# A state-space block with a ternary feed-forward on eight cores: buffers of the front re-divided, the seam between two matmul stages reordered, the last tile finished by banks

## The chip, the cores and the metric

The kernel runs on the 8 cores of one Trainium2 chip. Each core takes one of the 8 sequences of the batch and all the weights; nothing passes between cores. The time is device microseconds of the slowest core. TensorE multiplies, VectorE and ScalarE do element-wise work, POOL (GpSimd) some of it too, and SyncE only issues DMAs; ScalarE and POOL issue some as well. Each engine works through its own queue in the order in which the program wrote it, and waits on semaphores at the places written there.

## The reference

Two residual blocks with a layernorm behind each, for x of shape (8, 2048, 2048):

```python
def _selective_scan_ffn(x, Wi, Wo, A_log, Wb, Wc, Wdt, b_dt, Wg):
    z = x @ Wi.T;  gate = silu(x @ Wg.T)          # 128 channels
    dt = softplus(z @ Wdt.T + b_dt)
    # 16 states per channel: state = (1 + dt*A)*state + dt*z*B;  y = sum(state*C)
    return (y * gate) @ Wo.T
x = layernorm(x + _selective_scan_ffn(x, ...))
# feed-forward, ternary weights, activations rounded to 8 bits by row
h = x * rsqrt(mean(x*x) + EPS) * w_norm
value, gate = split(act_quant(h) @ weight_quant(w_gv).T)      # 2 x 8192
out = act_quant(value * silu(gate)) @ weight_quant(w_out).T
x = layernorm(x + out)
```

`weight_quant` scales by the mean of |w| over the whole matrix, so the matrix has to be read once before its first ternary value is known.

## The kernel before, in words

Per core there are 2048 tokens of 2048 features. The program has three stages.

**The front.** The scan runs in 64 steps: four quarters of 512 tokens, 16 states each. In a step POOL makes the decay row (`ak`, L338), VectorE runs the scan and two multiplications (L361, L356, L367), TensorE broadcasts B and C and sums over states. Beside the steps 16 token tiles of x (128 tokens, 1 MB, `res<-xn`) are normalised, in pairs, eight steps a pair (`tiles`): VectorE adds the scan's output (`add_res`, L421), ScalarE squares (L427), VectorE forms statistics (L446, L455, L468), ScalarE takes two square roots (`roots`, L433), rounds (L482), and issues the load of the x tile that will take the buffer just read (`xload`, L405). With three x buffers that is tile i+3. In the same loop the whole gate and value matrix (128 tiles of 1 MB, `wgvt`) streams through a ring of five 1 MB buffers; SyncE issues a load when the buffer's last reader is done (`ring_load`, L163), and ScalarE takes the sum of |w| (`abs_act`, L255), one tile a step and two in every fourth; from step 72 on VectorE takes some too (L267). x's columns for the scan (`xq`, 16 tiles) and the small weights pass through the same ring. At the end of a quarter VectorE makes y (`y_out`, L385), and POOL stores it (L389).

**The large stage** (L863) is the product with the gate and value matrix, ternary, by a Strassen-Winograd scheme of seven products per set; 128 sets alternate gate and value. u = value * silu(gate) goes to memory (`u_sp`). Meanwhile `w_out` is made ternary on ScalarE and stored (`qo_sp`).

**The seam.** The last stage needs u scaled by a factor per token, which is broadcast along rows by TensorE (`stage_rows`, L1007), copied by ScalarE (`c1b`) and multiplied into y by VectorE (`ring<-Ta,pvg`, L1016). SyncE loads y, Wo, the ternary `w_out` in 16 pieces of 1 MB (`load_qo`, L1044) and u in pieces of 0.5 MB (`load_u`, L1036); VectorE scales and rounds each u piece (`quant`, L1055 and L1057). u has three buffers.

**The last stage** (L1082): 16 token tiles, 256 matmuls of 128x512 over the hidden axis and four for the scan's output, into four banks in turn; then `finish`: eviction and residual (L1098), square (L1102), mean and variance, root, normalisation (L1115), and one store of 1 MB from POOL (L1118).

## Time and profile before

| | us |
|---|---|
| median of 3 runs | 3073.52 |
| lowest of them | 3071.57 |
| the profiled execution's own time | 3068.76 |
| its span on the slowest core (core 5) | 3067.2 |
| spans of the eight cores | 3057.2 to 3067.2 |
| TensorE busy | 2700.4 (88%) |
| VectorE busy | 1916.4 (62%) |
| ScalarE busy | 1634.5 (53%) |
| POOL busy | 531.4 (17%) |

Times in the rows count from the first instruction of the core. The DMA share is the mean busy share of the core's 16 DMA engines; the clock is the one granted to TensorE, as a share of 2.4 GHz (0.5 is 1.2 GHz). "A <- B" in a wait says that A sat idle until B was done.

### The profile page before, as it was taken

The numbers are of one execution on the slowest core, as the hardware profiler recorded it, in microseconds if no ns is written. First come the engines' busy times: TensorE is split into PE (matmuls) and PEld (weight loads), VectorE is DVE, ScalarE is ACT, GpSimd is POOL, SyncE is SP. The second block draws the span as 40 slices with busy tenths as digits, with TensorE's granted clock in tenths as the row PEclk, the third lists the DMA queues.
The fourth block names the chain that finished last, engine by engine and source line by source line (L and its number), as shares of the span: only waits on it lengthen the run. The fifth ranks groups of instructions, "written<-read, shape, count | busy, mean of one in ns | idle before, by whom it ended". The sixth has DMA issues, their size and how long they took to land.

```text
span 3067.2 us, 36752 instructions; the slowest of 8 cores (3057.2 to 3067.2 us)
## 1 busy us (share of the span) xinstructions
PE 2700.4 (88%) x12080; PEld 1200.8 (39%) x12080; DVE 1916.4 (62%) x2003; ACT 1634.5 (53%) x1956; POOL 531.4 (17%) x365
## 2 busy tenths in 40 slices
PE   3555521799999999999999999999999999999998
PEld 1112210344444444444444444444444444444443
DVE  3688876778777777867687777776552332423421
ACT  2677764676766776778888888886010100101000
POOL 1321100323232222322232222220000000000000
PEclk9777755899999999999999999999999999999999
DMA  9999989777777777769889998987862342332420
GB/s 317 331 313 333 292 293 345 236 218 210 224 213 219 220 219 213 221 193 235 235 237 232 225 234 230 243 232 218 280 206 83 115 133 83 125 123 83 155 72 28
DMA packets 264524, 645.28 MB, mean 210 GB/s; under 512 B 17872, under 2 KB 165376, under 8 KB 239120
## 3 DMA queue, kind: packets, MB, share of 16 engines
q1 hardware_dynamic: 172944, 522.77, 57.8%
q10 hardware_dynamic: 88320, 100.68, 10.7%
q0 software_dynamic: 3072, 19.49, 1.6%
q8 instruction: 98, 1.61, 0.2%
q14 instruction: 90, 0.74, 0.1%
HBM read 540.63 MB, written 102.24 MB: 210 GB/s over the span
## 4 chain that ended last, share of the span: by engine, by line
PE 59%; DMA 14%; DVE 10%; issue 7%; ACT 6%; POOL 1%; SPq 1%; ACTq 1%; DVEq 0%; POOLq 0%
PE pvg L863 31%; PE pvg L1082 28%; DMA ring<-wgvt 6%; DMA ringb<-wgvt 3%; DVE wop L768 2%; DMA res<-xn 2%; ACT ring L797 2%; DVE ub L903 1%; POOL ring L754 1%; DMA ring<-u_sp 1%; DVE sg L898 1%; DMA ringb<-xq 1%; ACT sn L878 1%; DMA ring<-xq 1%; DVE res L459 1%
## 5 line engine op out<-in xcount | busy, mean ns | idle before, releaser
L863 PE MATMUL pvg<-q,wop 128*128 128x512 f16 x4096 | 950.0, 380 | 6.3 <-ACT wop L758 3.5
L754 POOL TENSOR_SCALAR ring<-ring,wsc 128x1024 f32<-128x1024 f32 x254 | 437.3, 1725 | 1243.6 <-DMA ring<-wgvt 1091.9
L863 PEld LDWEIGHTS pvg<-q,wop 128*128 128x128 fp8e4 x4096 | 400.8, 98 | 494.4 <-issue 16.7
L878 ACT COPY sn<-pvg 128x512 f32<-128x512 f32 x512 | 294.3, 582 | 286.7 <-PE pvg L863 250.5
L1082 PE MATMUL pvg<-qob,Tb 128*128 128x512 fp8e4 x2048 | 444.8, 379 | 0.1
L1102 ACT ACTIVATE pvg<-Ta 128x2048 f32<-128x2048 f32 x16 | 30.1, 1883 | 774.2 <-DVE Ta L1098 722.5
L863 PE MATMUL pvg<-Ta,wop 128*128 128x512 f16 x1536 | 362.8, 379 | 10.1 <-ACT sn L878 6.2
L863 PE MATMUL pvg<-Tb,wop 128*128 128x512 f16 x1536 | 364.5, 380 | 3.8 <-ACT sn L878 3.8
L1098 DVE SCALAR_TENSOR_TENSOR Ta<-pvg,c2c,Ta 128x2048 f32<-128x2048 f32 x16 | 37.6, 2351 | 438.0 <-PE pvg L1082 438.0
L1082 PEld LDWEIGHTS pvg<-qob,Tb 128*128 128x128 bf16 x2048 | 200.0, 98 | 242.6 <-issue 1.1
L898 DVE TENSOR_TENSOR sg<-pvg,sn 128x1024 f32<-128x1024 f32 x128 | 156.7, 1224 | 177.6 <-PE pvg L863 121.4
L903 DVE TENSOR_TENSOR ub<-pvg,sn 128x1024 f32<-128x1024 f32 x128 | 156.2, 1220 | 139.4 <-ACT sn L878 76.5
L758 ACT ACTIVATE wop<-ring,magn 128x1024 fp8e4<-128x1024 f32 x192 | 220.5, 1149 | 24.6 <-POOL ring L754 14.8
L1082 PE MATMUL pvg<-q,Ta 128*128 128x512 fp8e4 x1024 | 225.1, 382 | 5.7 <-DVE Ta L1057 5.7
L863 PEld LDWEIGHTS pvg<-Ta,wop 128*128 128x128 fp8e4 x1536 | 148.9, 98 | 195.8 <-issue 19.1
L768 DVE TENSOR_TENSOR wop<-wop 128x1024 fp8e4<-128x1024 fp8e4 x128 | 215.6, 1684 | 14.0 <-DVE wop L768 0.9
L863 PEld LDWEIGHTS pvg<-Tb,wop 128*128 128x128 fp8e4 x1536 | 150.4, 98 | 186.7 <-issue 7.3
L1082 PE MATMUL pvg<-q,Tb 128*128 128x512 fp8e4 x1024 | 222.3, 379 | 0.8 <-DVE Tb L1057 0.8
L1055 DVE TENSOR_TENSOR ring<-ring,c1b 128x1024 f32<-128x1024 f32 x128 | 156.3, 1221 | 101.9 <-DMA ring<-u_sp 101.8
L911 DVE SCALAR_TENSOR_TENSOR sg<-sg,wsc,c1b 128x1024 f32<-128x1024 f32 x128 | 176.1, 1375 | 14.1 <-DVE sg L898 0.9
L1118 POOL DMA_DIRECT2D out<-Ta x16 | 8.6, 536 | 968.2 <-DVE Ta L1115 968.2
L915 DVE TENSOR_TENSOR ub<-ub,sg 128x1024 f32<-128x1024 f32 x128 | 156.8, 1225 | 14.0 <-DVE ub L903 0.9
(168 smaller groups left out, 2829.0 us busy)
## 6 DMA issues: line engine op xcount, KB each, us to landing
ring<-woutT SPq DMA_DIRECT2D x256, 512.0 KB, 5.7
ring<-wgvt SPq DMA_DIRECT2D x252, 512.0 KB, 7.1
ringb<-wgvt SPq DMA_DIRECT2D x77, 1024.0 KB, 13.0
u_sp<-ub ACTq DMA_DIRECT2D x128, 512.0 KB, 4.9
ring<-u_sp SPq DMA_DIRECT2D x128, 512.0 KB, 5.9
ring<-wgvt SPq DMA_DIRECT2D x51, 1024.0 KB, 12.9
res<-xn ACTq DMA_DIRECT2D x16, 1024.0 KB, 14.0
qo_sp<-qo_t ACTq DMA_DIRECT2D x128, 128.0 KB, 7.6
```

Of the source, the lines that this page charges most:

```text
L754: t = eng.do(lambda e: e.tensor_scalar(out=ap, in0=ap, scalar1=wsc[:, 1:2], scalar2=MAGIC, op0=ALU.mult, op1=ALU.add))
L758: t_A[(jp, h, i)] = ac.do(lambda e: e.activation(out=out, in_=ap, func=AF.Sign, bias=magn[:], saturate=False))
L768: t_as[(jp, h, o)] = dv.do(lambda e: e.tensor_tensor(out=A(o), in0=x, in1=y, op=op, saturate=False))
L797: t = ac.do(lambda e: e.activation(out=ap, in_=ap, func=AF.Identity, scale=wsc[:, 4:5], bias=magp[:]))
L863: t_pr[(n, name)] = pe.do(lambda e, k=k, w=w, m=m, o=o, first=first: e.matmul(o, w[:, k * 128:(k + 1) * 128], m[:, k * TS:(k + 1) * TS], s ...
L878: t_sn[(n, name)] = ac.do(lambda e: e.copy(out=sn[:, i * TS:(i + 1) * TS], in_=bank(h, b)))
L898: t = dv.do(lambda e: e.tensor_add(out=o, in0=p, in1=snv))
L903: t = dv.do(lambda e: e.tensor_add(out=o, in0=four(p), in1=four(snv)))
L911: t_e[(n, v)] = dv.do(lambda e: e.scalar_tensor_tensor(out=o3, in0=o3, scalar=wsc[:, 2:3], in1=cc, op0=ALU.mult, op1=ALU.mult))
L915: t_u[m] = dv.do(lambda e: e.tensor_mul(out=o, in0=o, in1=four(sgv)))
L1055: t = dv.do(lambda e: e.tensor_tensor(out=u3, in0=u3, in1=sc, op=ALU.mult))
L1082: t = pe.do(lambda e, j=j, b=b, w=w: e.matmul(po_(i)[:, b * TS:(b + 1) * TS], q2c[(i % 2) * 8 + c][:, j % 8 * 128:(j % 8 + 1) * 128], w[:, ...
```

## The change

- **Buffers.** The ring of the stream gets four buffers (`RING = 4`), x's token tiles get four (`NX = 4`). Memory stays the same. `xload` now fetches tile i+4, and four x tiles are loaded at the start.
- **The front's order.** `abs_act` stands ahead of `roots` in the loop. POOL's store of y moves out of `y_out` into `y_store`, which is issued in the second step of the next quarter.
- **The seam.** SyncE loads u's first piece ahead of `w_out`'s first piece and two more behind it. The sixth product of the last set stands ahead of `stage_rows`.
- **The end.** The last token tile has a routine of its own, `last_tile`: its matmuls go one bank of 512 columns after the other, each bank is evicted and squared when it is full, sums over three banks are formed while the fourth runs, the normalisation is shared by VectorE and ScalarE, and the result is stored in four pieces of 256 KB, from SyncE and ScalarE.

```diff
-RING = 5
+RING = 4
...
-    NX = 3
+    NX = 4
...
+    def y_store(q):
         po.wait(t_yf[q])
         t_ysp[q] = po.dma(one[2], lambda e: e.dma_start(
...
+        if t % KST == 1 and 0 < q <= 4:
+            y_store(q - 1)
+        abs_act(2 if t < NSTEP and t % 4 == 3 else 1)
         roots(t)
-        abs_act(2 if t < NSTEP and t % 4 == 3 else 1)
         tiles(t)
...
-        for b in range(4):
+        load_u(0, 0)
+        load_qo(0)
+        load_u(0, 1)
+        load_u(0, 2)
+        for b in range(1, 4):
             load_qo(b)
...
+    def last_tile():
+        i, c = NT - 1, lambda k: accg[:, k:k + 1]
...
+        for b in range(4):
+            pe.do(lambda e, b=b: e.matmul(bk(po_(i), b), yr[:, i * 128:(i + 1) * 128],
+                                          wo2[:, b * TS:(b + 1) * TS], start=True, stop=False),
+                  count=False)
+            for j in range(HC):
...
+                t = pe.do(lambda e, j=j, b=b, w=w: e.matmul(
+                    bk(po_(i), b),
+                    q2c[(i % 2) * 8 + j // 8][:, j % 8 * 128:(j % 8 + 1) * 128], bk(w, b),
+                    start=False, stop=(j == HC - 1)), count=(j == HC - 1))
+            if b == 0:
+                finish(i - 1)
...
+            t = dv.do(lambda e, b=b: e.scalar_tensor_tensor(
+                out=bk(lt(i), b), in0=bk(po_(i), b), scalar=c2c[:, i:i + 1], in1=bk(lt(i), b),
+                op0=ALU.mult, op1=ALU.add, accum_out=c(b)))
+            ac.wait(t)
+            sq.append(ac.do(lambda e, b=b: e.activation(
+                out=bk(po_(i), b), in_=bk(lt(i), b), func=AF.Square, accum_out=c(4 + b))))
...
+        t = ac.do(lambda e: e.activation(out=c(12), in_=c(7), func=AF.Sqrt, scale=1.0 / D,
+                                         bias=c(11)))
+        dv.wait(t)
+        t_r = chain(lambda e: e.reciprocal(out=c(12), in_=c(12)),
+                    lambda e: e.scalar_tensor_tensor(out=c(13), in0=c(10), scalar=-1.0, in1=c(12),
+                                                     op0=ALU.mult, op1=ALU.mult))
...
+            if b % 2 == 0:
+                t = dv.do(lambda e, b=b: e.tensor_scalar(
...
+                t = ac.do(lambda e, b=b: e.activation(out=bk(lt(i), b), in_=bk(lt(i), b),
...
+            q, s = (sp, lslot[b // 2]) if b % 2 == 0 else (ac, lslot[2 + b // 2])
+            q.wait(t)
+            ends.append(q.dma(s, lambda e, b=b: e.dma_start(out=bk(out[i], b), in_=bk(lt(i), b))))
...
         if n == NSET - 1:
+            products(n, [5])
             stage_rows(0, GATE)
             for c in range(2):
-                load_u(0, c)
                 quant(0, c)
-            load_u(0, 2)
...
-        products(n, [5, 6])
+        products(n, [5, 6] if n < NSET - 1 else [6])
```

ScalarE's queue around the roots of one pair of x tiles, in the second quarter of the scan. `accg` takes the sums of |w|, `st` holds the statistics, `ring0` to `ring4` are the semaphores of the stream's buffers. Before:

```order
L255 ACTIVATE ringb,accg<-ringb 128x2048 [waits ring3]
L497 CAST q<-ptr 128x8x128 [waits sPE]
L433 ACTIVATE st<-st,epsc 128x2 [waits sDVE]
L255 ACTIVATE ringb,accg<-ringb 128x2048 [waits ring4]
L433 ACTIVATE st<-st,epsc 128x2 [waits sDVE]
L255 ACTIVATE ring,accg<-ring 128x2048 [waits ring0]
L255 ACTIVATE ring,accg<-ring 128x2048 [waits ring1]
L255 ACTIVATE ringb,accg<-ringb 128x2048 [waits ring2]
L482 ACTIVATE qb<-res,magn 128x2048 [waits sDVE]
```

With the change:

```order
L255 ACTIVATE ring,accg<-ring 128x2048 [waits ring0]
L499 CAST q<-ptr 128x8x128 [waits sPE]
L255 ACTIVATE ring,accg<-ring 128x2048 [waits ring1]
L435 ACTIVATE st<-st,epsc 128x2 [waits sDVE]
L255 ACTIVATE ringb,accg<-ringb 128x2048 [waits ring2]
L255 ACTIVATE ringb,accg<-ringb 128x2048 [waits ring3]
L435 ACTIVATE st<-st,epsc 128x2 [waits sDVE]
L255 ACTIVATE ring,accg<-ring 128x2048 [waits ring0]
L484 ACTIVATE qb<-res,magn 128x2048 [waits sDVE]
```

Three Abs passes, each of which frees a buffer of the stream, stood behind the roots and now stand one ahead of the first and two more ahead of the second.

TensorE's queue at the end of the large stage: `wop` are the ternary weights, the rows with `onesf` the broadcast, `ring` is y's product that opens the last stage. Before:

```order
L863 MATMUL pvg<-q,wop 128x512 x7
L1007 MATMUL pvg<-Ta,onesf 128x512 [waits sDVE]
L1007 MATMUL pvg<-Ta,onesf 128x512
L1007 MATMUL pvg<-Ta,onesf 128x512 [waits sDVE]
L1007 MATMUL pvg<-Ta,onesf 128x512
L863 MATMUL pvg<-q,wop 128x512 x8
L863 MATMUL pvg<-Tb,wop 128x512 [waits sACT]
L863 MATMUL pvg<-Tb,wop 128x512 x7
L1071 MATMUL pvg<-ring 128x512 [waits sDVE,sACT,ld3]
```

With the change:

```order
L867 MATMUL pvg<-q,wop 128x512 x15
L1011 MATMUL pvg<-Ta,onesf 128x512 [waits sDVE]
L1011 MATMUL pvg<-Ta,onesf 128x512
L1011 MATMUL pvg<-Ta,onesf 128x512 [waits sDVE]
L1011 MATMUL pvg<-Ta,onesf 128x512
L867 MATMUL pvg<-Tb,wop 128x512 [waits sACT]
L867 MATMUL pvg<-Tb,wop 128x512 x7
L1079 MATMUL pvg<-ring 128x512 [waits sDVE,sACT,ld3]
```

One run of eight large-stage matmuls has moved from behind the four broadcasts to ahead of them.

SyncE's queue at the seam (`us0` to `us2`: u's stores). Before:

```order
L1026 DMA Ta<-y_sp 128x2048 [waits sACT,sPE,qs0,qs1,qs2,qs3]
L1027 DMA ring<-wo_sp 128x2048
L1044 DMA q<-qo_sp 128x4x1024 x4
L1036 DMA ring<-u_sp 128x4x256 [waits us0,us1,us2]
L1036 DMA ring<-u_sp 128x4x256 x2
L1044 DMA q<-qo_sp 128x4x1024 [waits sPE]
L1044 DMA q<-qo_sp 128x4x1024
```

With the change:

```order
L1030 DMA Ta<-y_sp 128x2048 [waits sACT,sPE,qs0,qs1,qs2,qs3]
L1031 DMA ring<-wo_sp 128x2048
L1044 DMA ring<-u_sp 128x4x256 [waits us0,us1,us2]
L1052 DMA q<-qo_sp 128x4x1024
L1044 DMA ring<-u_sp 128x4x256 x2
L1052 DMA q<-qo_sp 128x4x1024 x3
L1052 DMA q<-qo_sp 128x4x1024 [waits sPE]
L1052 DMA q<-qo_sp 128x4x1024
```

The three u pieces have moved from behind four megabytes of `w_out` to places behind none and one of them.

## Rows read from the trace of the kernel before

**Rows 1.** Busy time by stage. Columns: stretch, length, engines, clock, DMA share, GB/s.

```profile
0.00:540.00 540.00, 231.35 (x716) 87.58 (x716) 386.26 (x543) 333.29 (x349) 83.79 (x94) 0.71 0.96 318
...
2215.00:3054.00 839.00, 839.00 (x3888) 380.24 (x3886) 284.83 (x341) 65.56 (x61) 8.04 (x15) 1.00 0.34 111
3054.00:3067.20 13.20, 0.10 (x1) 0.00 (x0) 4.34 (x7) 2.30 (x3) 0.53 (x1) 0.68 0.19 79
```

**Rows 2.** Stretches of the front, columns as above.

```profile
10.00:540.00 530.00, 231.35 (x716) 87.58 (x716) 386.09 (x539) 333.29 (x349) 79.47 (x81) 0.70 0.96 320
210.00:220.00 10.00, 5.69 (x8) 1.52 (x8) 8.99 (x20) 5.86 (x7) 0.69 (x1) 0.56 0.59 223
...
390.00:400.00 10.00, 4.45 (x6) 1.16 (x5) 8.71 (x19) 4.50 (x8) 0.00 (x0) 0.50 0.43 153
...
480.00:540.00 60.00, 11.25 (x40) 5.10 (x40) 34.99 (x32) 26.83 (x27) 0.00 (x0) 0.50 1.00 342
...
313.00:401.00 88.00, 46.28 (x141) 17.41 (x141) 74.87 (x118) 60.68 (x63) 10.58 (x15) 0.72 0.88 282
```

**Rows 3.** Waits up to 560 us: who waited for whom, total us, times, longest.

```profile
DVE res L421 <- DMA res<-xn: 35.7, 6, 10.1
...
ACT st L433 <- DVE st L455: 30.7, 8, 5.5
```

**Rows 4.** TensorE in order of time at the seam: start us, us, line.

```profile
2138.72 1.89 PE L863 MATMUL pvg<-q,wop 128*128 128x512 f16 x8
2140.44 1.89 PE L863 MATMUL pvg<-Tb,wop 128*128 128x512 f16 x8
...
2148.84 16.61 PE L1082 MATMUL pvg<-q,Ta 128*128 128x512 fp8e4 x64 [5.65 <-DVE Ta L1057]
```

**Rows 5.** VectorE in order of time at the seam.

```profile
2139.05 1.22 DVE L1016 TENSOR_TENSOR ring<-Ta,pvg 128x1024 bf16<-128x1024 f32 x1 [2.99 <-PE pvg L1007]
2146.57 1.23 DVE L1055 TENSOR_TENSOR ring<-ring,c1b 128x1024 f32<-128x1024 f32 x1 [6.29 <-DMA ring<-u_sp]
```

**Rows 6.** Stretches of the seam, columns as in Rows 1.

```profile
2163.00:2171.00 8.00, 8.00 (x43) 4.14 (x42) 5.44 (x16) 0.00 (x0) 0.00 (x0) 1.00 0.68 220
2171.00:2210.00 39.00, 38.94 (x174) 17.43 (x173) 11.38 (x23) 1.48 (x2) 0.00 (x0) 1.00 0.99 321
2145.00:2155.00 10.00, 6.16 (x17) 2.31 (x18) 8.01 (x8) 1.06 (x1) 0.00 (x0) 0.66 0.97 296
```

**Rows 7.** The chain that ended last, at the end: start us, us, what.

```profile
3054.28 2.37 DVE Ta L1098 x2
...
3056.74 2.01 ACT pvg L1102 x2
...
3059.76 1.35 DVE Ta L1115
...
3061.64 0.55 POOLq L1264
```

**Rows 8.** DMA issues of the page: KB each, median us from issue to landing.

```profile
res<-xn ACTq DMA_DIRECT2D x16, 1024.0 KB, 14.0
```

**Rows 9.** SyncE's issues in order of time: start us, us, line.

```profile
175.24 11.53 SPq L163 DMA_DIRECT2D ringb<-wgvt  x3
195.01 2.22 SPq L163 DMA_DIRECT2D ring<-wgvt  x2
...
2123.34 0.42 SPq L1027 DMA_DIRECT2D ring<-wo_sp  x1
```

**Rows 10.** DMA issues of the seam: KB each, us from issue to landing.

```profile
ring<-wo_sp SPq DMA_DIRECT2D x1, 512.0 KB, 7.8
```

**Rows 11.** Operations of 512 columns (min/median/max ns), and a 128 KB store.

```profile
L356 DVE TENSOR_TENSOR uk<-w_s,pb x64: 653/661/687, 52.6 to 393.9; 128x512 f32<-128x512 f32 x64
...
L308 ACT ACTIVATE dt_s<-pg,bdt_s x4: 680/692/701, 46.9 to 282.6; 128x512 f32<-128x512 f32 x4
...
2119.65 3.25 DMA qo_sp<-qo_t
```

More of the change, by code:

```diff
@@ L1089, in load_ln @@
+    lslot = [slot(f"lo{i}") for i in range(4)]
     def load_ln(i):
@@ L1247, in build_program @@
         load_ln(i)
-        if i + 1 < NT:
-            for c in range(8):
-                load_u(i + 1, c)
-                quant(i + 1, c)
-        finish(i)
-    sp.wait(t_out[NT - 1], t_out[NT - 2])
+        for c in range(8):
+            load_u(i + 1, c)
+            quant(i + 1, c)
+        if i < NT - 2:
+            finish(i)
+    last_tile()
+    sp.wait(t_out[NT - 2], t_out[NT - 3])
     s2.close()
```

34 lines of the change are left out of this document (31 added, 3 removed).

## The prediction

> **What bounds the kernel now.** I read the profile from coarse to fine: busy time by stage, then inside each of the three places that the change touches the waits, the stretches and the order of instructions. By stage [rows 1], TensorE is busy all the time in the last stage (839.00 of 839.00 us, at full clock), and the change leaves those matmuls as they are, so nothing is to be had there but its two edges. The front, up to 540 us, is another matter: TensorE is busy for 231 of 540 us, and the DMA engines for 96%. The front streams the whole gate and value matrix once, and its floor is the bytes. From 10 to 540 us the share is 0.96 [rows 2], so about 530 x 0.04 = 21 us of DMA time are lost; that is all that the front can give as long as the DMA rate stays. The reader should see where they are lost: 4.1 us in 210 to 220 (share 0.59), 5.7 in 390 to 400 (0.43); the stretch 313 to 401, the scan's last 16 steps, loses 88 x 0.12 = 10.6 us. Where the front is a pure stream (480 to 540) the share is 1.00 at 342 GB/s, so a 1 MB tile takes 1.049/342 = 3.07 us.
>
> The waits [rows 3] say why DMA time is lost before that. VectorE sits six times, 35.7 us in all, until x's token tile has landed; the longest is 10.1, the other five are about 5.1 each. ScalarE sits eight times, 30.7 us, with its square root (L433) until VectorE's statistics are done, and behind that root in its queue stand the Abs passes that give the stream's buffers back. So the loop, not the DMA, sets the pace there, the buffers are full of landed tiles, and the stream stops.
>
> At the seam TensorE ends the last value product at 2142.3 and starts the first real matmuls of the second stage at 2148.84 [rows 4]. VectorE shows what was late: `ring<-ring,c1b` begins at 2146.57, after 6.29 us for the DMA of u's first piece [rows 5]. After that gap the granted clock is 0.66 from 2145 to 2155, between its two levels of 1.2 and 2.4 GHz, while it is 1.00 in the stretches after it [rows 6]: the first 64 matmuls take 16.61 us [rows 4]. In the last stage 3888 matmuls take 839 us [rows 1], 0.216 each, so 64 would take 13.8; the half clock costs 2.8 us.
>
> At the end the last matmul is over at 3054.1 (0.10 us busy in the last stage of [rows 1]), and 13.1 us of serial work follow [rows 7]: eviction 2.37, square 2.01, small steps, normalisation 1.35, POOL's store issued at 3061.64, its 1 MB landed at 3067.2, 5.56 us later.
>
> **The front, part by part.** Four x buffers in place of three move each x load one tile earlier. Before, the second tile of a pair is asked for two loop steps ahead of its use and arrives late; now it is asked for nine steps ahead. Steps take about 5 us each (16 in 88 us), so some 45 us stand against a landing of 14.0 [rows 8]: the six waits go. What that is worth is not 35.7 us: where the DMA is saturated VectorE only waits for something else. It is worth DMA idle time. In 313 to 401 the loop takes 88 us, two x waits are in it, so it would take 78; the DMA work in it is 88 x 0.88 = 77.4. The two nearly meet; of the 10.6 idle us I count 8 as gained and leave 2.6 for the ill fit.
>
> Putting the Abs passes ahead of the roots frees three tiles per pair of x tiles 3.8 us earlier on average (30.7 / 8), up to 5.5. This is cover of the right size for 210 to 220: of 4.1 us I count 3. The root itself comes up to two Abs passes later, but VectorE asks for it only after its next scan step, and ScalarE had arrived early there in all eight cases, so nobody waits for it. Of the other 21 - 10.6 - 4.1 = 6.3 us, spread in small pieces, I count 2.
>
> Four stream buffers in place of five take one tile, 3.07 us, out of what is in flight during a pause of ScalarE. The nearest row for such a pause: SyncE, which issues the stream, is idle from 186.8 (three issues begin at 175.24 and take 11.53) to 195.01, 8.2 us [rows 9]. With four buffers and one of them being read, three tiles or 9.2 us are still in flight, so this pause is just covered. Bounds: nothing if every pause is covered; 3.07 us at each of eight long pauses (two per quarter of the scan), 25 us, if none is. I take 1 us, since the pause in the row is the shorter. The fourth x load at the start moves 1 MB earlier; the bytes are the same, the stream is saturated there: nothing. The store of y is issued two steps later: POOL used to wait there for VectorE with the decay rows of later steps standing behind; POOL is busy for 84 of the 540 us [rows 1], and VectorE has decay rows two steps ahead, so I cost it at nothing; without that slack it is one store's issue, 0.55 [rows 7], at four places. Front: 8 + 3 + 2 - 1 = 12 us gained; from 17 gained (all but 4 us of the idle time) to 2 lost (13 less five uncovered pauses).
>
> **The seam.** u's first piece is asked for ahead of the four 1 MB pieces of w_out instead of behind them. The 0.5 MB that now stands right before it is issued at 2123.34 [rows 9] and takes 7.8 us to land [rows 10], so u's piece lands near 2133 instead of 2146.5; what is late next is the row broadcast and its scale. The product moved ahead of it (a run of eight, 1.72 us, as from 2138.72 to 2140.44 in [rows 4]) delays the scaling `ring<-Ta,pvg` from 2139.05 [rows 5] to 2140.8; it takes 1.22, and from the first step on u's piece to the matmuls it is 2148.84 - 2146.57 = 2.3 us more: they start at 2144.3, 4.5 us earlier, after a gap of about 1 us. No half clock follows, another 2.8. So TensorE wins 7.3 us at that point. But 10 MB of w_out and u follow on SyncE's queue, and there the DMA share is 0.99 from 2171 to 2210; only 2163 to 2171 has room, 8 x 0.32 = 2.6 us [rows 6]. TensorE's lead beyond that comes back as waits for the later w_out pieces. Bounds: 0 to 7.3; I take 2.6, since the saturated row is the one next to the tile that all later ones queue behind. All loads that u is moved past still land before they are needed: w_out's second megabyte is 5 MB into the queue, near 2141 at 16 us for 5 MB (342 GB/s, and 2 us over), and its matmuls come 3.5 us after 2144.3.
>
> **The end.** The last tile's 260 matmuls go bank by bank, so three quarters of eviction, square and sums hide under TensorE's work; if that cover failed they would cost what they do now. Left after the last matmul: 0.18 wait, eviction of 512 columns 0.66 + 0.09, square 0.7 + 0.15 (ScalarE's 512-column row is 0.692 [rows 11]), root 0.3, two small steps 0.44, hand-overs 0.4: the scale is known after 2.9 us. Then ScalarE normalises two quarters (0.69 each) with a store's issue (0.55 [rows 7]) between: the last store is issued after 4.9 us. A quarter is 256 KB; its landing lies between 3.25 (a 128 KB store at a quiet time [rows 11]) and 5.56 (1 MB): on a line between them 3.6. Tail 8.5, gain 13.1 - 8.5 = 4.6; with 5.56, 2.6; with 3.25, 5.0.
>
> The Trainium skill (DMA: Bandwidth & Descriptors, Rules for kernel authors) speaks against splitting: it asks for at least 1 MiB per DMA and to coalesce small ones. By its fixed 2.0 us plus size over 436 GB/s (section Anatomy of one DMA) a quarter would land in an estimated 2.6 us and the whole in 4.4, which would make the gain about 4.4. The trace agrees on the kind (128 KB takes more than half as long as 1 MB) and not on the size.
>
> **The sum.** 12 + 2.6 + 4.6 = 19.2 us. The profiled run's own time is 3068.76 (1.56 more than its span): 3049.6. The runs shown have their median at 3073.52 and their lowest at 3071.57, 4.8 and 2.8 above the profiled one; I add 3.8, so the kernel before counts as 3072.5 and 3053 is the forecast.
>
> **The rivals.**
> - *The fourth buffer eats the front's gain.* The pauses that free nothing grow by what the x waits gave back. For it: 8.2 us of pause against 9.2 in flight is thin. Against it: the early Abs passes shorten just those. 0 - 2.6 - 4.6: 3065.
> - *Everything pays in full.* Front 17, seam 7.3 (if w_out's late pieces have slack), end 5: 3043. Against it: a share of 0.99 has no slack.
> - *The seam hands all back.* TensorE's lead turns into one wait of 4 to 5 us for a w_out piece and the clock falls again, as it did in [rows 6], for 2.8 us: 12 + 0 + 4.6: 3056. The Trainium skill (TensorE: Matmul & The Clock Gate, Loop structure matters more than you think) says just this of bursts that follow a DMA wait; by that the seam's lead is lost whenever the wait comes in one piece.
> - *Slower: the stream starves with four buffers.* Place: every pause of ScalarE longer than three tiles (9.2 us). Price 3.07 each, eight of them 25: 3072.5 + 25 - 2.6 - 4.6 = 3090. It decides from three such pauses on, which outweigh seam and end. For it: 1 MB tiles spread over 16 engines finish unevenly; against it: the pause in [rows 9] is a microsecond short of that.
>
> **How the numbers follow.** Forecast 0.52, fourth buffer 0.20, everything in full 0.12, seam back 0.08, slower 0.08. The predicted time is that of the first, 3053. From 3041 to 3069 all but the last and the tails are held, a little over 8 in 10. Two per cent is 61 us, about what a measurement of this kernel can tell from no change; faster than 3011 would need more than all of the front's idle time, seam and end together, and slower than 3134 two and a half times the worst price: 0.01 each, 0.98 between.
>
> **What would show it.** Front: no wait of VectorE for x's token tiles; the DMA share from 10 to 540 us near 0.98; the first product of the large stage about 12 us earlier. A longer list of SyncE pauses with a share below 0.9 in them would prove the fourth buffer too few. Seam: a gap near 1 us before the first matmuls of the second stage and full clock behind it, and new waits on w_out pieces of 4 to 5 us in all. End: 8 to 9 us from the last matmul to the end. The forecast is wrong if the front's DMA share doesn't rise, or if w_out's pieces never make TensorE wait.

## The result and the profile after

The changed kernel takes 3055.34 us (median), the kernel before 3073.54 on the same chip; the ratio is 0.9943, 95% interval 0.9929 to 0.9957, so it is about 18 us faster, less than 2%. In some runs, of this and of other kernels, the cores of one die show a lower granted clock and take longer; these are left out of the ratio and of all ratios and medians below (without them the two are 3054.9 and 3073.5), and of e_ys only the front is read for that reason. The forecast was 3053, the range 3041 to 3069. The total came as forecast; the front's terms and the seam's did not come for the reasons given.

The two traces are compared by stages that both have, each as the mean of the eight cores, since the slowest core is another one (core 5 before, core 7 after). The front ends with the first product of the large stage, the large stage with the first transposes of the seam (`stage_max`), the seam with the first products of the second token tile, and the tail is what follows the last matmul. The seam is cut once more where the first token tile's products start.

| us, mean of 8 cores | before | after | difference | forecast |
|---|---|---|---|---|
| front | 556.7 | 544.8 | -12.0 | -12 |
| large stage | 1560.9 | 1560.2 | -0.7 | 0 |
| seam, up to the first token tile's products | 25.7 | 21.9 | -3.9 | -4.5 |
| seam, from there to the second tile's | 64.1 | 67.6 | +3.5 | |
| seam in all | 89.8 | 89.5 | -0.3 | -2.6 |
| last stage | 841.0 | 841.0 | 0.0 | 0 |
| tail | 13.1 | 8.4 | -4.7 | -4.6 |
| span | 3061.6 | 3044.0 | -17.6 | -19.2 |

By stage, the page's span and a table of stretches of core 7 (stretch, length, busy time of the engines with their instructions, granted clock, DMA share, GB/s):

```profile
span 3053.3 us, 36798 instructions; the slowest of 8 cores (3034.4 to 3053.3 us)
...
2205.00:3044.80 839.80, 839.80 (x3892) 380.62 (x3890) 288.50 (x352) 67.82 (x67) 8.04 (x15) 1.00 0.34 111
3044.80:3053.30 8.50, 0.15 (x1) 0.00 (x0) 2.57 (x9) 2.64 (x5) 0.00 (x0) 0.77 0.34 124
```

As in [rows 1], TensorE is busy all the time in the last stage, at full clock. The row behind it is the tail, 8.5 us where it was 13.1.

The front, the stretches of [rows 2] on the slowest core of the changed kernel:

```profile
10.00:540.00 530.00, 230.99 (x718) 86.33 (x718) 397.48 (x543) 337.14 (x352) 78.66 (x81) 0.70 0.98 325
210.00:220.00 10.00, 5.42 (x8) 1.51 (x8) 8.99 (x19) 9.29 (x11) 1.97 (x3) 0.66 0.98 304
313.00:401.00 88.00, 51.47 (x155) 18.27 (x155) 81.48 (x127) 70.17 (x69) 10.13 (x15) 0.69 1.00 327
390.00:400.00 10.00, 5.00 (x13) 1.17 (x13) 6.74 (x13) 6.14 (x5) 0.59 (x1) 0.50 1.01 343
```

All three holes are closed: 0.98 where 210 to 220 had 0.59, 1.00 where 313 to 401 had 0.88, 1.01 where 390 to 400 had 0.43 (a packet counts with its whole time in the stretch in which it starts, so a share can pass 1). From 10 to 540 the share is 0.98 at 325 GB/s instead of 0.96.

The waits up to 560 us (who waited for whom, total us, times, longest), those that answer to [rows 3] and the new ones:

```profile
POOL y_sp L391 <- DVE ybf L387: 21.5, 1, 21.5
...
DVE st L470 <- ACT st L435: 10.0, 3, 4.0
...
DVE st L455 <- ACT st L435: 4.4, 3, 2.3
```

No row is left in which VectorE waits for x's token tiles, nor one of more than 1 us in which ScalarE's root waits for VectorE's statistics. The last two rows are new: VectorE waits for the root, 14.4 us in all, since the root now stands behind Abs passes. POOL waits once for y, 21.5 us, where the same view of before has four waits of 42.3 us in all, so the store is out of the way of the decay rows.

The seam: the page's groups of TensorE that wait for `w_out` (busy, mean ns, idle before and what ended most of it), and TensorE in order of time (start, us, line, the idle time before it and what ended it), where [rows 4] had the gap up to 2148.84 and 16.61 us for 64 matmuls:

```profile
L1090 PE MATMUL pvg<-qob,Tb 128*128 128x512 fp8e4 x1920 | 418.9, 380 | 5.0 <-DMA qob<-qo_sp 5.0
...
L1090 PE MATMUL pvg<-q,Ta 128*128 128x512 fp8e4 x1024 | 222.8, 379 | 3.7 <-DMA q<-qo_sp 2.9
...
2130.17 1.02 PE L1079 MATMUL pvg<-ring 128*128 128x512 bf16 x4
2131.99 13.97 PE L1090 MATMUL pvg<-q,Ta 128*128 128x512 fp8e4 x64 [0.80 <-DVE Ta L1065]
2145.80 1.04 PE L966 MATMUL pvg<-identf,Mx 128*128 128x128 f32 x8
...
2156.81 7.07 PE L1090 MATMUL pvg<-q,Ta 128*128 128x512 fp8e4 x32 [2.23 <-DMA q<-qo_sp]
...
2176.52 7.07 PE L1090 MATMUL pvg<-qob,Tb 128*128 128x512 fp8e4 x32 [1.94 <-DMA qob<-qo_sp]
2185.88 8.67 PE L1090 MATMUL pvg<-qob,Tb 128*128 128x512 fp8e4 x32 [2.29 <-DMA qob<-qo_sp]
```

The gap is 0.8 us and the first 64 matmuls run at full clock, 13.97 us. The lead is then handed back in waits for `w_out`'s pieces: 2.23, 1.94, 2.29 us and smaller ones, 7.9 in all on this core (5.0 for the pieces in `qob`, the second half of `w_out`, and 2.9 for those in `q`, the first). On the mean of the eight cores such waits in the seam come to 0.5 us before and 4.5 with the change.

The end, the chain of work that ended last (start, us, what) and the stores in the table of DMA issues (KB each, median us from issue to landing):

```profile
3034.80 10.16 PE pvg L1111 x47
...
3045.06 0.77 DVE Ta L1118 x2
...
3045.91 0.72 ACT pvg L1122 x2
...
3047.44 0.17 DVE accg L1143
...
3047.69 0.82 ACT Ta L1153
...
3048.99 0.81 ACT Ta L1153
...
3049.88 0.36 ACTq L1157 DMA_DIRECT2D out<-Ta  x1
...
out<-Ta ACTq DMA_DIRECT2D x2, 256.0 KB, 2.9
```

The last matmul is over at 3044.96 and the last store issued at 3049.88, 4.9 us later, as reckoned; 3.4 us after that the span ends. What follows the issue in the kernel before is not the landing alone. Its store, and POOL's last instructions (L1264; duration, ns, and start, us):

```profile
out<-Ta POOLq DMA_DIRECT2D x1, 1024.0 KB, 4.2
...
L1264 POOLq DRAIN  x1: 5334/5334/5334, 3061.6 to 3061.6; - x1
```

The 1 MB landed 4.2 us after its issue (4.1 to 4.2 on the eight cores), and POOL's closing DRAIN went on for 1.15 us more, to 3066.98; the span ends 1.4 us after the landing. In the changed kernel POOL's last store is that of the tile before, its DRAIN is over 51 us before the last landing, and the span ends 0.3 us after it.

### The profile page after: what moved, and what is told of

The parts are those of the page before. It is cut to its first block, busy times and chain, and to the rows that moved or that the text cites. A ratio compares the mean times of both kernels' runs of the same rounds, so it can differ in the third digit from the quotient of the medians.

```text
span 3053.3 us, 36798 instructions; the slowest of 8 cores (3034.4 to 3053.3 us)
## 1 busy us (share of the span) xinstructions
PE 2698.2 (88%) x12080; PEld 1199.2 (39%) x12080; DVE 1910.0 (63%) x2015; ACT 1642.3 (54%) x1964; POOL 500.8 (16%) x364
## 4 chain that ended last, share of the span: by engine, by line
PE 65%; DMA 13%; DVE 9%; issue 6%; ACT 5%; SPq 1%; POOL 1%; ACTq 1%; DVEq 0%; POOLq 0%
PE pvg L867 36%; PE pvg L1090 25%; DMA ring<-wgvt 8%; DVE wop L772 2%; PE pvg L1111 2%; DMA ringb<-wgvt 2%; ACT ring L801 2%; DMA ring<-u_sp 1%; DMA ringb<-xq 1%; DVE ub L907 1%; DVE sg L902 1%; ACT sn L882 1%; DVE sg L915 1%; SPq L1052 1%; ACT ring L255 1%
## 5 line engine op out<-in xcount | busy, mean ns | idle before, releaser
L758 POOL TENSOR_SCALAR ring<-ring,wsc 128x1024 f32<-128x1024 f32 x254 | 408.0, 1609 | 1269.4 <-DMA ring<-wgvt 1120.3
L1090 PE MATMUL pvg<-qob,Tb 128*128 128x512 fp8e4 x1920 | 418.9, 380 | 5.0 <-DMA qob<-qo_sp 5.0
L1090 PEld LDWEIGHTS pvg<-qob,Tb 128*128 128x128 bf16 x1920 | 187.7, 98 | 234.3 <-issue 9.4
L907 DVE TENSOR_TENSOR ub<-pvg,sn 128x1024 f32<-128x1024 f32 x128 | 156.2, 1221 | 156.1 <-ACT sn L882 88.2
L1090 PE MATMUL pvg<-q,Tb 128*128 128x512 fp8e4 x896 | 194.5, 379 | 0.8 <-DVE Tb L1065 0.8
## 6 DMA issues: line engine op xcount, KB each, us to landing
ringb<-wgvt SPq DMA_DIRECT2D x67, 1024.0 KB, 10.4
```

The lines of the kernel that those rows point to most:

```text
L758: t = eng.do(lambda e: e.tensor_scalar(out=ap, in0=ap, scalar1=wsc[:, 1:2], scalar2=MAGIC, op0=ALU.mult, op1=ALU.add))
L907: t = dv.do(lambda e: e.tensor_add(out=o, in0=four(p), in1=four(snv)))
L1090: t = pe.do(lambda e, j=j, b=b, w=w: e.matmul(po_(i)[:, b * TS:(b + 1) * TS], q2c[(i % 2) * 8 + c][:, j % 8 * 128:(j % 8 + 1) * 128], w[:, ...
```

## The experiments

All of them change the changed kernel; the second column of the table says what is undone or moved. They come from three chips: the first four rows after the changed kernel and the last row from one, the next four from another, e_two, e_ys and e_best from a third. The kernel before took 3070.1 (with e_bnd 3067.8), 3068.9 and 3069.4 us there. e_ring3, e_ring3x5, e_seam_old and e_half are one execution each. The same kernel moves by some 2 us in the front from measurement to measurement (the changed kernel 544.8 and 542.4), and the same code of the seam by 1.5 on the mean of cores (88.0 to 89.5 in the seven traces that have the seam's code as in the change), so smaller differences are not read. The columns hold us; front and seam are means of the eight cores, and "buffers" gives those of the stream and those of x.

| run | what differs | front | seam | whole (median) |
|---|---|---|---|---|
| changed kernel | | 544.8 | 89.5 | 3054.9 |
| e_buf | buffers 5 and 3 | 542.7 | 89.4 | 3049.7 |
| e_roots | roots ahead of Abs | 547.0 | 89.5 | 3054.6 |
| e_ring3 | buffers 3 and 4 | 569.3 | 88.0 | 3075.9 |
| e_ring3x5 | buffers 3 and 5 | 572.5 | 88.4 | 3081.9 |
| e_after2 | nothing | 542.4 | 89.3 | 3049.4 |
| e_seam_old | seam as before | 541.9 | 88.8 | 3048.9 |
| e_half | half the bytes of 12 `w_out` pieces | 541.4 | 82.3 | 3038.9 |
| e_early | y, `Wo`, two `w_out` pieces loaded earlier | 541.1 | 87.0 | 3044.1 |
| e_two | buffers 5 and 3, roots ahead of Abs | 557.0 | 88.2 | 3065.1 |
| e_ys | y stored as before | 541.2 | | |
| e_best | buffers 5 and 3, loads as in e_early | 539.9 | 85.2 | 3045.3 |
| e_bnd | reduction ahead of a quantisation | 541.5 | 88.4 | 3048.7 |

### Which edit closes the front's holes

The forecast gave 8 of the front's 12 us to the buffers and 3 to the Abs passes. The buffers were undone alone, and the order alone:

```diff
 e_buf
-RING = 4
+RING = 5
...
-    NX = 4
+    NX = 3
 e_roots
+        roots(t)
         abs_act(2 if t < NSTEP and t % 4 == 3 else 1)
-        roots(t)
```

> The changed kernel with the buffers of before: five for the stream, three for x's token tiles; all orders stay as changed. The front ended at 556.7 us before and ends at 544.8 with the change (start of the large stage, mean of eight cores). My theory: the x buffers carry 8 of the 12 us, so the large stage starts near 553 and VectorE waits for x's tiles again, about 35 us. Rival: the order of the Abs passes alone gives the gain, and the start stays near 545 although the waits are back. Second rival: the buffers carry everything, 557.

> The changed kernel with the square roots ahead of the Abs passes again, as before; four and four buffers stay. My theory: 3 to 5 us of the front's 12 are lost, the large stage starts near 549. Rival: with four stream buffers the early Abs passes are what keeps the stream from starving, and the start goes back to 557 or beyond. Second rival: the order is worth nothing, 545.

By the forecast's terms e_buf should have its first large product 7 us later than the changed kernel (8 lost, 1 for the fourth stream buffer got back), and e_roots 3 us later. Measured: e_buf 542.7 (0.9931 of the kernel before, interval 0.9913 to 0.9949), 2 us earlier; e_roots 547.0, 2 us later. So undoing the larger term costs nothing, and undoing the smaller one about its price, at the edge of the scatter. Of e_buf, the stretches and the waits up to 560 us on its slowest core:

```profile
10.00:540.00 530.00, 225.88 (x706) 84.95 (x718) 397.12 (x544) 336.09 (x352) 78.26 (x81) 0.70 0.98 325
210.00:220.00 10.00, 4.35 (x7) 1.52 (x8) 9.41 (x15) 7.01 (x9) 2.74 (x3) 0.50 1.01 340
313.00:401.00 88.00, 44.50 (x144) 16.32 (x148) 80.63 (x127) 68.17 (x68) 10.17 (x15) 0.72 0.99 314
...
DVE res L423 <- DMA res<-xn: 14.9, 5, 3.9
...
ACT st L435 <- DVE st L457: 9.8, 5, 3.6
```

VectorE waits for x's token tiles again, five times and 14.9 us, and yet the stream never stops: 0.99 in 313 to 401 and 1.01 in 210 to 220. The Abs passes alone have closed both holes. In e_roots the same two stretches:

```profile
210.00:220.00 10.00, 4.49 (x8) 1.26 (x8) 8.99 (x20) 8.70 (x10) 1.94 (x3) 0.83 0.98 312
313.00:401.00 88.00, 49.45 (x155) 17.77 (x155) 81.47 (x128) 69.48 (x71) 10.18 (x15) 0.69 0.98 324
...
ACT st L435 <- DVE st L457: 15.3, 6, 4.4
```

Here ScalarE's root waits again, six times and 15.3 us, and the buffers alone have closed both holes. Two theories were left: that each of the two is a remedy for the same loss, or that the one edit of the front common to both runs, POOL's later store of y, carries the gain. They were told apart by undoing both, and by undoing the store:

```diff
 e_two
-RING = 4
+RING = 5
...
-    NX = 4
+    NX = 3
...
+        roots(t)
         abs_act(2 if t < NSTEP and t % 4 == 3 else 1)
-        roots(t)
 e_ys
-    def y_store(q):
         po.wait(t_yf[q])
...
-        if t % KST == 1 and 0 < q <= 4:
-            y_store(q - 1)
```

> The changed kernel with five stream buffers, three buffers for x's token tiles and the roots ahead of the Abs passes, all three as in the kernel before; of the front's edits only the later store of y is left. Theory A (two remedies for one loss, so that either alone gives the gain, and with both undone it is gone): first large product at 554 to 557 us, share 0.96 from 10 to 540, VectorE's waits for x's tiles back at about 35 us. Theory B (the store of y carries the gain): 542 to 547, share 0.98. Theory C (the gains add: 2 to 3 us for the order, nothing for the buffers): 545 to 548.

> The changed kernel with one part undone: a quarter's y is stored by POOL right behind its product, as in the kernel before, and not two loop steps later; everything else is the change. Two theories of the front, after the runs that undid the buffers alone and the order of Abs passes and roots alone and found the first large product at 542.7 and 547.0 us (changed kernel 542.4 to 544.8, before 556.7). Theory A (two remedies for one loss): buffers and Abs order each take the loop's pace below the stream's, and the store is worth nothing: first large product within 2 us of the changed kernel's, 541 to 547. Theory B (the store carries it): POOL's wait for VectorE held up the decay rows behind it at each of the quarters, and the 12 us are its: first large product at 554 to 557, DMA share of 10 to 540 us back at 0.96, total 10 to 12 us above the changed kernel.

e_two has its first large product at 557.0, where the kernel before has it (556.7), and is 0.9989 of the kernel before (0.9971 to 1.0007). Its rows are those of before:

```profile
10.00:540.00 530.00, 230.93 (x702) 88.46 (x714) 386.30 (x534) 331.85 (x347) 75.10 (x81) 0.69 0.96 319
210.00:220.00 10.00, 5.28 (x8) 1.53 (x8) 9.22 (x16) 5.78 (x8) 3.22 (x3) 0.50 0.47 170
313.00:401.00 88.00, 46.94 (x137) 18.67 (x141) 75.13 (x116) 60.93 (x63) 9.56 (x14) 0.67 0.89 290
...
DVE res L423 <- DMA res<-xn: 36.0, 7, 9.6
...
ACT st L435 <- DVE st L457: 32.6, 8, 5.5
```

36.0 us of waits for x's tiles and 32.6 for the statistics, share 0.96, the holes at 0.47 and 0.89. In e_ys the first large product came at 539.1 to 544.5 us on the eight cores, 541.2 on the mean, and the stretch 313 to 401 is full, here on core 5:

```profile
313.00:401.00 88.00, 45.91 (x148) 16.08 (x148) 82.02 (x129) 68.94 (x70) 11.20 (x16) 0.74 1.00 328
```

So the store is worth nothing. It follows that the 12 us are one loss with two remedies that do not add: the Abs passes alone are enough, and the buffers alone leave at most 2 to 5 us of it (547.0 against 544.8 and 542.4). Why the Abs order also makes up for a late x tile was not tried apart; what the rows show is that with the order alone the waits for x fall from 36.0 to 14.9 us and no longer stop the stream.

### How many buffers the stream needs

The rival that came out slower had the stream starving with four buffers. With three, the other one going to nothing (e_ring3) or to x (e_ring3x5):

```diff
 e_ring3
-RING = 4
+RING = 3
 e_ring3x5
-RING = 4
+RING = 3
...
-    NX = 4
+    NX = 5
```

> The changed kernel with three stream buffers in place of four, x's four stay. This prices one stream buffer beyond the one that was taken. My theory: two tiles in flight are 6.1 us, less than pauses of about 8 us of ScalarE, so eight or so pauses starve the stream by up to 2 us each: the large stage starts at 550 to 560. Rival (the loop's own pace and not the stream sets the front): 545 to 547. Rival (the stream needs depth everywhere, in the pure stream too): 570 and more, with a DMA share below 0.95 from 480 to 540 us.

> Three stream buffers and five for x's token tiles, everything else as changed. If a fifth x buffer still carries something, this starts the large stage earlier than the run with three and four; my theory says no, x's tiles are no longer waited for, so the two agree within 2 us.

The front grows to 569.3 and 572.5, 25 to 30 us more than with four; with five (e_buf) it is 542.7, at most 2 us less than with four. Both expectations for three buffers were missed: e_ring3 was to come at 550 to 560 (nearer is its rival of 570 and more), and the two runs were to agree within 2 us (they differ by 3, on cores that scatter over 8 and 18). Of e_ring3:

```profile
10.00:540.00 530.00, 222.76 (x711) 86.33 (x712) 378.10 (x526) 329.52 (x343) 82.09 (x81) 0.70 0.95 311
210.00:220.00 10.00, 5.47 (x24) 2.62 (x24) 9.69 (x11) 10.00 (x12) 0.69 (x1) 0.66 0.75 299
313.00:401.00 88.00, 51.51 (x156) 20.02 (x156) 82.82 (x126) 70.29 (x73) 11.61 (x17) 0.67 0.95 311
```

The hole at 210 to 220 is back in part (0.75); most of the loss is spread, 0.95 in 313 to 401 and in the whole alike, at 311 GB/s instead of 325. On the mean of the eight cores the DMA engines are idle for 29.7 us between 10 us and the first large product, against 13.2 in the changed kernel; the other 8 of the 24.5 us are more busy time for the same bytes. The rival's price of 25 us was met one buffer too early, but its mechanism, eight pauses of one tile each, is not what these rows show.

### Why the seam gave nothing

Three runs: the seam's two edits undone; half the bytes of `w_out`'s pieces 4 to 15 left out (the last stage then uses the other half twice, so its products are other numbers with the same matmuls); and y, `Wo` and two pieces of `w_out` asked for earlier, without SyncE's wait for the last stores of the ternary `w_out` ahead of them. e_after2 is the changed kernel again, on the same chip.

```diff
 e_seam_old
-        load_u(0, 0)
-        load_qo(0)
-        load_u(0, 1)
-        load_u(0, 2)
-        for b in range(1, 4):
+        for b in range(4):
             load_qo(b)
+        for c in range(3):
+            load_u(0, c)
...
-            products(n, [5])
...
-        products(n, [5, 6] if n < NSET - 1 else [6])
+        products(n, [5, 6])
 e_half, in load_qo
-            in_=qo_sp[4 * b:4 * b + 4]
+            in_=qo_sp[4 * b:4 * b + (2 if b >= 4 else 4)]
...
 e_early, in first_loads
+        sp.wait(t_pr[(NSET - 3, "P5")])
+        t_y0[0] = sp.dma(one[3], lambda e: e.dma_start(out=ta32[:, 0:S], in_=y_sp))
         for f in hfree:
             sp.wait(*f)
-        sp.wait(t_pr[(NSET - 3, "P5")], *(t_os[i] for i in range(2 * HC - NO, 2 * HC)))
-        t_y0[0] = sp.dma(one[3], lambda e: e.dma_start(out=ta32[:, 0:S], in_=y_sp))
         t_y0[0] = sp.dma(one[3], lambda e: e.dma_start(out=wo2, in_=wo_sp))
-        load_u(0, 0)
         load_qo(0)
-        load_u(0, 1)
-        load_u(0, 2)
-        for b in range(1, 4):
+        load_qo(1)
+        for c in range(3):
+            load_u(0, c)
+        for b in range(2, 4):
             load_qo(b)
```

> The changed kernel with the seam of before (u's pieces behind four of w_out, the product behind the broadcast). Stretch from the transposes of the row maxima to the first large matmul of the second token tile, mean of eight cores: 89.8 us before, 89.5 with the change. Theory now: the seam is bound by the bytes that SyncE asks for after 2123 us, so what TensorE starts earlier it hands back; 89 to 91 here, with TensorE's first matmuls of the last stage 4.5 us later after the transposes (26.3 in place of 21.9) and hardly a wait for w_out's pieces. Rival: the change's seam is worth 2.6 as forecast and a slower DMA in that one run hid it: 92 or more.

> The changed kernel with half the bytes of w_out's pieces 4 to 15 left unloaded (TensorE reads each loaded half twice, so the product is not the reference's): 6 of 16 MB less at the seam, the number of loads and matmuls stays. If bytes bind the seam, TensorE's waits for w_out's pieces vanish and the stretch falls from 89.5 to 82 to 84. If the waits come from the order or the issue of loads, it stays at 88 to 90.

> The changed kernel with the seam's loads started earlier: y is loaded as soon as the first half's operands are free, SyncE no longer waits for the last stores of the ternary w_out before the first loads (the later wait for them stays), and two of w_out's pieces go ahead of u's first, which cannot be read sooner. If bytes bind the seam, the DMA starts about 7 us sooner and the stretch falls by 4 to 7 us, to 83 to 86, and the time to about 3049 (0.992 of before). If TensorE's or VectorE's chain binds, 89 and 3055.

> The changed kernel again, unchanged, as the yardstick for the run with the early loads on the same chip: ratio 0.994 to the kernel before, seam stretch 89 to 90, front end near 545, last stage's tail 8.4.

e_seam_old has the old split, 25.4 and 63.4, and the sum 88.8: TensorE starts 3.5 us later than in the changed kernel on the same chip (21.9) and the sum does not change (89.3). TensorE's waits for `w_out`'s pieces change instead: 0.2 us on the mean of cores with the old order, 4.2 in e_after2. e_half takes 82.3 on each of the eight cores, with no wait of TensorE for a piece of `w_out`; the changed kernel has 85.3 to 93.8 over its cores. The 90 us from the first transpose, of both on their slowest cores:

```profile
2110.10:2200.10 90.00, 81.23 (x355) 36.25 (x356) 41.70 (x82) 8.97 (x11) 0.00 (x0) 0.98 0.92 287
...
2105.30:2195.30 90.00, 88.89 (x402) 41.08 (x405) 57.79 (x99) 11.06 (x12) 0.00 (x0) 1.00 0.85 269
```

TensorE is busy for 81.23 of 90 us in the changed kernel and for 88.89 in e_half, so with the early start 7 us of the seam hang on the pieces' arrival. Over the same 90 us the eight cores of before move 294 GB/s on the mean and those of the changed kernel 293: the bytes that have to come are the same, and in both kernels SyncE asks for the first of them (y) 0.2 to 0.9 us after the first transposes, behind its waits for the last products and stores of the large stage, which the change does not touch. e_early moves that start: SyncE asks for y 11.7 us, for `Wo` 6.4 and for two pieces of `w_out` 6.0 and 5.1 to 5.4 us ahead of the first transposes, 3.5 MB that no longer stand in the queue. On its slowest core, where these come at 2101.67:

```profile
2089.99 0.33 SPq L1028 DMA_DIRECT2D Ta<-y_sp  x1
...
2095.64 1.27 SPq L1052 DMA_DIRECT2D q<-qo_sp  x2
```

Its seam is 87.0 on the mean, 2.3 less than on the same chip without it, where 4 to 7 were expected; 3044.1 against 3049.4, ratios to the kernel before 0.9917 (0.9888 to 0.9946) and 0.9923 (0.9894 to 0.9952), so the total doesn't tell them apart; the stage is outside of the 88.0 to 89.5 that it has otherwise. The run changes the order of the loads too, so their earlier start is not tried alone.

The share in the seam is 0.92, though, not 1.00. The forecast took its hole at 2163 to 2171 [rows 6] for room that an earlier TensorE would fill. SyncE's own waits say who holds it: in the kernel before (core 5), and in the changed one on cores 7 and 5:

```profile
SPq L66 <- PE pvg L962: 11.8, 1, 11.8
...
SPq L66 <- DVE hcl L970: 10.4, 1, 10.4
...
SPq L66 <- PE pvg L966: 9.4, 1, 9.4
```

The second half of `w_out` goes to memory that the large stage used, and SyncE may ask for it only when each engine has done what stands ahead of that place in the program; the last of it are `stage_max(1)`'s transposes on TensorE and the reduction on VectorE behind them, which gives the second half of the tokens its largest values. Before, the transposes stood behind TensorE's late first products. After, they come earlier on every core, 36.7 to 37.2 us after the first transposes instead of 40.3 to 44.7; but on the slowest core the reduction stands behind something else. So the hole is not filled there, it is elsewhere. The stretch (columns as in [rows 1]), then VectorE in order of time:

```profile
2150.00:2158.00 8.00, 5.10 (x24) 2.11 (x23) 3.45 (x6) 0.00 (x0) 0.00 (x0) 1.00 0.73 236
...
2154.13 1.23 DVE L1063 TENSOR_TENSOR ring<-ring,c1b 128x1024 f32<-128x1024 f32 x1 [10.46 <-DMA ring<-u_sp]
...
2156.07 1.22 DVE L970 TENSOR_REDUCE hcl<-pvg 128x8 f32<-128x1024 f32 x1
```

The transposes are done at 2146.8, and the reduction (`hcl<-pvg`) starts at 2156.07, behind the quantisation of u's fourth piece, which waits 10.46 us for its load. On four cores of the changed kernel (0, 3, 4, 7) the second half of `w_out` is asked for 46.9 to 47.9 us after the first transposes and the seam takes 90.8 to 93.8; on the other four 40.9 to 43.9, and 85.3 to 87.6. So the last run put the reduction ahead:

```diff
 e_bnd
     quant(0, 2)
-    quant(0, 3)
     mm2_begin(0)
...
     t_bnd += [t_os[i] for i in range(2 * HC - NO, 2 * HC)]
+    quant(0, 3)
     sF.close()
```

> The changed kernel with one pair of instructions of VectorE moved: the quantisation of u's fourth piece comes behind the reduction of the second half's largest values, and SyncE's wait at the boundary is for what stood ahead of that reduction only. No other engine's order changes. Theory A (the seam is set by the moment from which SyncE may issue the second half of w_out, and that waits for the reduction): over the cores of the changed kernel that issue comes 40.9 to 47.9 us after the first transpose, and the second token tile's first products 43.9 to 46 us behind it. Here the reduction comes 1.2 us behind the second transposes (36.9 after the first) on every core, the issue at 39 to 42, the seam at 84 to 87 us on every core (mean 85.5, before 89.4), total 3 to 4 us below the changed kernel, 3044 to 3048. Theory B (the bytes alone set it): the issue comes earlier, but the loads behind it land when they did, the seam stays at 88 to 90 on the mean, with cores spread over 85 to 94, total 3049 to 3053.

VectorE and SyncE's wait in e_bnd, slowest core:

```profile
2146.82 1.23 DVE L970 TENSOR_REDUCE hcl<-pvg 128x8 f32<-128x1024 f32 x1 [3.27 <-PE pvg L966]
2152.86 1.23 DVE L1063 TENSOR_TENSOR ring<-ring,c1b 128x1024 f32<-128x1024 f32 x1 [4.81 <-DMA ring<-u_sp]
...
SPq L66 <- DVE hcl L970: 1.3, 1, 1.3
```

The reduction now follows the transposes at once and the wait falls from 10.4 to 1.3; the second half is asked for 40.4 to 42.8 us after the first transposes on every core, as the first theory said. The seam does not follow in full: 88.4 on the mean where 85.5 was expected, 86.9 to 89.6 over the cores. The late cores are gone (none above 90, against four of eight), the mean stays in its scatter. From the issue to the second token tile's products it now takes 46.8 us on the mean where it took 44.8, so two of the three microseconds that the issue gained come back behind it. So the wait at the boundary belongs to the late cores, and the mean is held by something else, the bytes in the first place (share 0.94 to 0.97 on the eight cores from the first load to 85 us after the transposes); the first theory was right about the issue and wrong about the mean. That the bytes hold it is argued from these shares, not tried in a run of its own. The total, 3048.7 (ratio 0.9932, 0.9917 to 0.9947), shows no gain over the changed kernel.

### Both together

Five stream buffers and three for x, the Abs passes ahead of the roots, and the loads of e_early:

```diff
 e_best
-RING = 4
+RING = 5
...
-    NX = 4
+    NX = 3
... (first_loads as in e_early)
```

> The changed kernel with five stream buffers and three buffers for x's token tiles as before (so the Abs passes ahead of the roots are the front's remedy), and with the loads at the seam in another order: y ahead of the last output weights' wait, w_out's first two 1 MB pieces ahead of u's first. If the buffers are not needed and the order of loads is worth the 2.3 us seen in its own run: first large product at 540 to 545, seam (first transpose to the second token tile's products) 87 us on the mean of cores instead of 89.4, total 3043 to 3047, some 2 to 5 us below the changed kernel. If the seam's 2 us were the chip's scatter: 89, total 3048 to 3051.

3045.29 us where the kernel before took 3069.4 on the same chip, ratio 0.9923 (0.9906 to 0.9941). Front 539.9, seam 85.2, tail 8.4; its large stage is 4 us shorter than the changed kernel's, which no edit explains and which lies in that stage's scatter (1548 to 1567 on single cores). The ratio is that of the changed kernel's second measurement (e_after2), so the totals don't tell the two apart. Nor does the front: its code is that of e_buf (542.7), and e_ys, with the changed kernel's buffers, has 541.2 on the same chip. That this kernel is better rests on the seam alone, 3.0 below that of e_two on the same chip.

## Why the prediction was right, and where it was not

**Front, -12: the size right, in part by luck; the shares wrong.** The ceiling of 21 us held. The step that failed is the one that gave each hole to the edit beside it, 8 us in 313 to 401 to the x buffers and 3 in 210 to 220 to the Abs passes. Each edit alone closes both holes (e_buf, e_roots), and without both they are back (e_two). The sizes were off as well, and the errors cancelled. On the mean of the eight cores the DMA engines' idle time fell by 9.5 us in 313 to 401 (forecast 8), by 4.2 in 205 to 225 (3) and by 2.5 in 401 to 480 (of the 2 for small pieces), 16.2 in all. Of that, 1.9 came back as idle time in other places and 2.3 as more busy time for the same bytes, where the forecast took off 1 for the stream's buffer: 12.0 are left. That nobody waits for the later root was wrong: VectorE waits 14.4 us for it, beside a stream that is at 0.98, and so it costs nothing. POOL's store at nothing was right (e_ys). The sign of too few buffers did not come: SyncE's pauses of more than 7 us in the front are six with the change and nine before, on the slowest cores, and the lowest share in one is 0.93, where two of before had 0.62 and 0.40. The fourth stream buffer at 1 us stands: 0 to 2 measured, in a run that takes an x buffer back as well, and 25 to 30 for the next one.

**Seam, -2.6: the step wrong, -0.3 measured.** TensorE's start came 3.9 us earlier (forecast 4.5), after a gap of 0.8 (about 1), at full clock (2.8 saved). That it would be DMA-bound was right too, and so were the new waits for `w_out` (4 to 5 us forecast, 4.5 on the mean of cores) and the upper bound: without those waits the seam is 82.3 (e_half), 7.5 below before, where the bound was 7.3. What failed is "only 2163 to 2171 has room": the hole is SyncE standing at the boundary, 11.8 us before, and an earlier TensorE moves it without filling it. Its end hangs on TensorE only as long as the transposes come last there. With the change they do so on one core (5); on three the reduction starts 3 to 4 us behind them, on the other four 8 to 9, with u's fourth piece on VectorE ahead of it. The first four have a seam of 86.9 on the mean and the others of 92.1; since the cores of before lie between 85.9 and 92.9, that alone shows no gain. That this wait makes the whole difference is not borne out: without it (e_bnd) the mean is 88.4, and what holds it there beyond the bytes stays open.

The result is that of the rival in which the seam hands all back, 3056, which had a chance of 0.08; the two totals are too near each other to choose by, the stages choose. Of its mechanism, one long wait and a fallen clock, little is seen: no single wait for a piece is longer than 2.4 us in this trace. On core 7 the clock stayed at 1.00 through the wait of 2.23 us and fell to 0.74 only from 2186 to 2192, after waits of 1.94 and 2.29, for 1.6 us (8.67 instead of 7.07 for 32 matmuls); on the other seven cores it stayed at 1.00. In e_after2 it fell on three cores, after waits of 2.67, 2.21 and 2.17 us, and not on a fourth after 2.71. The Trainium skill (TensorE: Matmul & The Clock Gate, Loop structure matters more than you think) sets matmuls back to back against a loop with a long DMA wait ahead of every matmul, which then runs cold; these cores show some of that, and it is the small part of the loss.

**End, -4.6: right, -4.7 measured, with one term mis-read.** The scale was known 2.7 us after the last matmul (forecast 2.9) and the last store issued after 4.9 (4.9); ScalarE's normalisation of a quarter took 0.81 instead of 0.69, the issue 0.36 instead of 0.55. The four quarters landed 2.6 to 3.2 us after their issue, and the last landing and the end of the span came 3.4 us after the last issue, where 3.6 was forecast. Both ends of the line that gave 3.6 were not landings of one store alone. The 5.56 runs to the end of the span; the row 3061.64 [rows 7] is POOL's DRAIN (L1264), the 1 MB landed after 4.2, and the DRAIN and the last semaphores took the other 1.4. The 3.25 [rows 11] is a store that stood behind one of 512 KB, issued 0.57 us earlier from the same queue; the four stores of 128 KB before it (issued from 2104 to 2114) landed in 1.8 (median):

```profile
2119.08 0.38 ACTq L926 DMA_DIRECT2D u_sp<-ub  x1
...
qo_sp<-qo_t ACTq DMA_DIRECT2D x4, 128.0 KB, 1.8
```

A line between 1.8 and 4.2 would give a quarter 2.1 us; the last one took 3.1, with others under way, and 0.3 us of program end follow. So 3.6 came near by luck. Of the 4.7 us, 2.6 are the earlier last issue, 1.0 the shorter landing and 1.0 that no DRAIN of POOL stands at the end any more; no run takes the end's edits apart, so these shares rest on the rows alone. The Trainium skill's formula (DMA: Bandwidth & Descriptors, Anatomy of one DMA), 2.0 us plus size over 436 GB/s, is a fit for DMAs on GpSimd's path. Its estimate of 4.4 for 1 MB lies 0.2 above POOL's 4.2; the 2.6 for 256 KB lies at the lower end of the 2.6 to 3.2 of quarters that SyncE and ScalarE issued. Its rule of at least 1 MiB per DMA (Rules for kernel authors) is meant for bandwidth, and no run here tries it against the four quarters alone.

**The sum.** The stages lose 17.6 us where 19.2 were forecast. Of the difference the seam's term is 2.3 too high, and 0.7 of the large stage was not in the sum. 3055.34 lies 2.3 above 3053. The prediction's two per cent as the least that a measurement can tell was far too wide: the interval of the ratio is 0.14% to either side, 4 us.

## What to carry to other kernels

Where one stream is short of time, count its idle time once and don't divide it among the edits by where they stand: remedies for one loss need not add, and which of them is needed is known only when each is undone alone and then both. Before a hole in the DMA share is taken for room, look up what the issuing queue waited for there; it may be a wait that the change leaves standing or replaces. When an engine is made to start earlier on work whose bytes start at the same time, expect the lead back as waits; the bytes' own start has to be moved. Before a duration is taken from a row, look at what else stood in the same queue, and whether the row ends with the landing or with the program.

## What the runs showed of the hardware that was not expected

- The number of buffers for the stream of 1 MB loads has an edge: five 542.7 (with one x buffer less), four 544.8 and 542.4, three 569.3 us for the same front. With three, most of the loss is spread over the whole stream (311 GB/s instead of 325), not gathered in holes.
- The same seam code takes 85 to 94 us on the cores of one run, and with fewer bytes 82.3 on every one: the spread came from the loads and not from TensorE.
- POOL's closing DRAIN took 5.2 to 5.3 us on every core of both kernels. Where POOL issued the program's last store, it ended 1.15 us after that store's landing; where it had ended long before, the span ended 0.3 us after the last landing instead of 1.4.
- A 128 KB store landed in 1.8 us (median of four) without a larger store just ahead of it in its queue and in 3.25 behind one of 512 KB; four of 256 KB on two queues at the quiet end landed in 2.6 to 3.2.
